# Window attention with a depthwise convolution on eight cores: the convolutions of the last two images divided anew among the engines

### What is the reference?

```python
# layer 0: shifted 7x7 windows, 6 heads of 32 channels
xs = jnp.roll(x, (-SHIFT, -SHIFT), axis=(1, 2))
...
qkv = (xw @ qkv_w + qkv_b).reshape(B, NW, L, 3, NH, HD)
...
attn = jnp.einsum('bwihd,bwjhd->bwhij', q, k)
attn = attn + bias[None, None] + mask[None, :, None]
attn = jax.nn.softmax(attn, axis=-1)
out = jnp.einsum('bwhij,bwjhd->bwihd', attn, v).reshape(B, NW, L, C)
out = out @ proj_w + proj_b
...
# layer 1: depthwise 3x3
out = jax.lax.conv_general_dilated(x, w, window_strides=(1, 1), padding='SAME', ..., feature_group_count=C)
return out + b
...
x = x + _L0_conv_ref(_gn(x), ...)
x = x + _L1_conv_ref(_gn(x), ...)
```

### Which lines change?

The same convolutions are computed, by other engines and at other times.

- Image 6, main: VectorE keeps strips 0 to 5. Strips 4 and 5 run in one piece at the end of their slots (8, 2) and (8, 3) instead of between the attention operations. The last 15 rows go to TensorE in portions of 4, 4, 4 and 3 rows, placed in slots (8, 0) to (8, 2).
- Image 6, tail: ScalarE and GpSimd keep steps 0 and 1; the last 13 rows go to TensorE in portions of 5, 5 and 3 rows.
- Image 7, main: 32 rows in four pieces of eight on VectorE, two pieces at a time with their operations alternating; 25 rows on TensorE in portions of 9, 9 and 7 rows at the end.
- Image 7, tail: steps 0, 1 and 3 on ScalarE and GpSimd, step 2 whole on VectorE, at its end.
- ScalarE makes all diagonals: those of image 6 in slots (7, 6), (7, 7) and (8, 0), those of image 7 after the schedule.
- The padding of image 7: VectorE pads `x1m`, GpSimd `x1t`.
- In slot (8, 1) the transposes come ahead of the projection, and `o_lows` comes earlier. In the last slots the sums for the statistics go to `psO` instead of `psR`.

```diff
-MAIN_DRAIN, TAIL_DRAIN = 6, 2
+EARLY_MAIN, EARLY_TAIL = 6, 2
+PIECES, PIECE_ROWS = 4, 8
+LAST_STEPS, VECTOR_STEP = (0, 1, 3), 2
...
+        def main_streamed(n, r):
+            return 0 <= n < IMAGES - 1 and not (n == IMAGES - 2 and r >= EARLY_MAIN)
+
+        def tail_streamed(n, r):
+            return 0 <= n < IMAGES - 1 and not (n == IMAGES - 2 and r >= 2 * EARLY_TAIL)
...
+        EARLY = pieces(IMAGES - 2, False, EARLY_MAIN * MAIN_STEP, MAIN_ROWS - 2, 4)
+        EARLY += pieces(IMAGES - 2, True, EARLY_TAIL * TAIL_STEP, TAIL_ROWS - 2, 5)
+        LATE = pieces(IMAGES - 1, False, PIECES * PIECE_ROWS, MAIN_ROWS - 2, 9)
+        JOBS = EARLY + LATE
...
 # TensorE
+            def convolve(k):
+                img, is_tail, row, nrows = JOBS[k]
...
+                if k == len(EARLY):
+                    pe.wait_ge(edges_main, 5)
+                if k >= 2:
+
+                    pe.wait_ge(drain_out, k - 1)
+                for i, tap in enumerate(TAPS):
+                    if k == len(EARLY):
+                        pe.wait_ge(diag_late, i + 1)
...
+                if (n, r) == (IMAGES, 1):
+                    transpose_probs(*o)
...
-                if live(*o):
+                if live(*o) and (n, r) != (IMAGES, 1):
                     transpose_probs(*o)
+                if n == IMAGES and r in (0, 2):
+                    convolve(3 * r // 2)
...
+                if n == IMAGES and r == 3:
+                    convolve(4)
...
+                if n == IMAGES and r < 2:
+                    convolve(r + 1)
...
+            for k in range(5, len(JOBS)):
+                convolve(k)
 # ScalarE
+                if n == IMAGES and r in (1, 2, 3):
+                    evict_job(r)
...
+            def evict_job(k):
+                img, is_tail, row, nrows = JOBS[k]
+
+                act.wait_ge(drain_conv, k + 1)
...
+            def first_tap_of_piece(p):
+                if p == 0:
+
+                    act.wait_ge(edges_main, 5)
+                    act.wait_ge(gn[1], GN[1] * IMAGES)
+                    act.wait_ge(conv_m, 8 * STRIPS_DONE)
+                    act.wait_ge(pt_out, ALL)
...
+            first_tap_of_piece(0)
+            first_tap_of_piece(1)
+            evict_job(5)
+            diagonals(last, False, 0, 9)
+            products(last, 0, 0)
+            first_tap_of_piece(2)
+            first_tap_of_piece(3)
+            evict_job(6)
+            products(last, 0, 1)
+            products(last, 0, 2)
+            products(last, 0, 3)
+            products(last, 2, 0)
+            evict_job(7)
+            products(last, 2, 1)
+            products(last, 2, 2)
+            products(last, 2, 3)
+            evict_job(8)
+            for share in range(SHARES):
+                products(last, 6, share)
+            evict_job(9)
 # GpSimd
             schedule(slot)
+            tail_edges()
+            for q in LAST_STEPS:
+                for share in range(SHARES):
+                    add_products(IMAGES - 1, 2 * q, share)
 # VectorE
-                conv = streamed(*c, MAIN_DRAIN)
+                conv = main_streamed(*c) and (n, r) not in ((IMAGES, 2), (IMAGES, 3))
...
-                if c == (IMAGES - 1, 0):
-                    tail_diagonals()
...
+                if (n, r) == (IMAGES, 3):
+                    main_edges()
+                if main_streamed(*c) and not conv:
+                    for i in range(1, 9):
+                        convolve(*c, i)
...
+            def main_edges():
...
+                dve.wait_ge(gn[1], GN[1] * (IMAGES - 1) + 6)
...
+            def convolve_pair(pair):
+                n, base = IMAGES - 1, 8 * STRIPS_DONE + 16 * pair
+                for i in range(1, 9):
+                    for p in (2 * pair, 2 * pair + 1):
+                        k = 2 * (i - 1) + p % 2
...
+                        if i == 1:
+
+                            dve.wait_ge(conv_start, STRIPS_DONE + p + 1)
+                        else:
+
+                            dve.wait_ge(conv_m, base + k - 1)
...
+            def convolve_tail():
+                n, q = IMAGES - 1, VECTOR_STEP
...
             schedule(slot)
+            for pair in range(PIECES // 2):
+                convolve_pair(pair)
+            convolve_tail()
```

More of the change, by code:

```diff
@@ L172, in swin_conv_kernel @@
         bias_table = sem("bias_table")
-        diag_main = sem("diag_main")
-        diag_tail = sem("diag_tail")
+        diag_early = sem("diag_early")
+        diag_late = sem("diag_late")
+        edges_main = sem("edges_main")
+        edges_tail = sem("edges_tail")
+        conv_t = sem("conv_t")
         drain_conv = sem("drain_conv")
@@ L288, in swin_conv_kernel, with made @@
         LAST_STEP = IMAGES * STEPS - 1
+        def made(n, r):
+            if n == IMAGES - 1:
+                return STEPS_DONE + LAST_STEPS.index(r // 2)
+            return step(n, r)
+        STRIPS_DONE = (IMAGES - 2) * STRIPS + EARLY_MAIN
+        STEPS_DONE = (IMAGES - 2) * STEPS + EARLY_TAIL
         def closes(n, r):
@@ L299, in gidx, with pieces, job_bank, job_y @@
             return n * STRIPS + r
[L303 to L316, removed]
+        def pieces(img, is_tail, first, end, size):
+            return [(img, is_tail, row, min(size, end - row)) for row in range(first, end, size)]
+        EARLY = pieces(IMAGES - 2, False, EARLY_MAIN * MAIN_STEP, MAIN_ROWS - 2, 4)
+        EARLY += pieces(IMAGES - 2, True, EARLY_TAIL * TAIL_STEP, TAIL_ROWS - 2, 5)
+        LATE = pieces(IMAGES - 1, False, PIECES * PIECE_ROWS, MAIN_ROWS - 2, 9)
+        JOBS = EARLY + LATE
+        def job_bank(k):
+            return psR[:, k % 2, 0:JOBS[k][3] * WW]
+        def job_y(k):
+            img, nrows = JOBS[k][0], JOBS[k][3]
+            base = img % NX * XS + (9 * 128 if img == IMAGES - 2 else 0)
+            base += sum(j[3] for j in JOBS[:k] if j[0] == img) * WW
+            return Xm[:, base:base + nrows * WW]
+        def diagonal(img, is_tail, tap):
+            base = (img - 1) % NX * XS + (9 * is_tail + tap) * 128
             return Xm[:, base:base + 128]
+        def piece_bank(p):
+            return psC[:, 0, 0:PIECE_ROWS * WW] if p == 0 else psS[:, p - 1, 0:PIECE_ROWS * WW]
         def schedule(slot):
@@ L354, in slot @@
                 cn, cr = stage(n, r, LAG_TAIL)
-                if cr % 2 and streamed(cn, cr, 2 * TAIL_DRAIN):
+                if cr % 2 and tail_streamed(cn, cr):
                     q = cr // 2
@@ L369, in _, with store_job, store_pieces, store_step @@
             schedule(slot)
-            for k, (is_tail, row, rows, _) in enumerate(drain_list):
+            def store_job(k):
+                img, is_tail, row, nrows = JOBS[k]
                 sp.wait_ge(drain_out, k + 1)
-                dst = (y_tail if is_tail else y_main)[IMAGES - 1, :, row * WW:(row + rows) * WW]
-                sp.dma_start(dst, drain_y(k)).then_inc(drain_stored, 16)
+                dst = (y_tail if is_tail else y_main)[img, :, row * WW:(row + nrows) * WW]
+                sp.dma_start(dst, job_y(k)).then_inc(drain_stored, 16)
+            def store_pieces(pair):
+                for p in (2 * pair, 2 * pair + 1):
+                    sp.wait_ge(conv_m, 8 * STRIPS_DONE + 16 * pair + 15 + p % 2)
+                    sp.dma_start(y_main[IMAGES - 1, :, p * PIECE_ROWS * WW:(p + 1) * PIECE_ROWS * WW],
+                                 ym[:, p % 2, 0:PIECE_ROWS * WW]).then_inc(stored[p % 2], 16)
+            def store_step(q):
+                if q == VECTOR_STEP:
+                    sp.wait_ge(conv_t, 8)
+                else:
+                    sp.wait_ge(conv_p, 8 * (made(IMAGES - 1, 2 * q) + 1))
+                sp.dma_start(y_tail[IMAGES - 1, :, q * TAIL_STEP * WW:(q * TAIL_STEP + tail_rows(q)) * WW],
+                             yt[:, q % 2, 0:tail_rows(q) * WW]).then_inc(stored_t[q % 2], 16)
+            for k in range(len(EARLY) + 1):
+                store_job(k)
+            store_step(0)
+            store_pieces(0)
+            store_job(len(EARLY) + 1)
+            store_step(1)
+            store_pieces(1)
+            store_job(len(EARLY) + 2)
+            store_step(VECTOR_STEP)
+            store_step(3)
             for b in range(2):
[L376 to L379, removed]
+                for sems, count in ((stored, STRIPS_DONE + PIECES), (stored_t, STEPS_DONE + STEPS)):
+                    sp.wait_ge(sems[b], 16 * len(range(b, count, 2)))
+            sp.wait_ge(drain_stored, 16 * len(JOBS))
         @block.tensor
@@ L530, in averages @@
                 last.then_inc(averaged[k], 1)
+            def convolve(k):
+                img, is_tail, row, nrows = JOBS[k]
+                if k == 0:
+                    pe.wait_ge(v_out, 2 * ALL)
+                    pe.wait_ge(qk_out, 4 * ALL)
+                    pe.wait_ge(fixed, FIX * (IMAGES - 1))
+                    pe.wait_ge(taken[0], 2 * IMAGES)
+                    pe.wait_ge(diag_early, 9)
+                if (img, is_tail) == (IMAGES - 2, True):
```

(141 more changed lines are left out.)

14 lines of the change are left out of this document (6 added, 8 removed).

### Where does the old version spend its time?

The page is one execution under the profiler, slowest core; times in us unless marked ns, Lnnn a source line. Parts: engine busy times, 40 slices in busy tenths (PEclk is TensorE's granted clock), DMA queues, the critical chain, the costliest instruction groups (busy, mean ns, idle before and its releaser), DMA issues.

```text
span 971.7 us, 36665 instructions; the slowest of 8 cores (960.9 to 971.7 us)
## 1 busy us (share of the span) xinstructions
PE 861.1 (89%) x15696; PEld 699.3 (72%) x15696; DVE 796.6 (82%) x1288; ACT 720.3 (74%) x1339; POOL 688.5 (71%) x943
## 2 busy tenths in 40 slices
PE   0799998999999999999999999999999999995282
PEld 0678887887778777887778777877777887874141
DVE  3166565579989899889989899989988899988896
ACT  0576665678978798878977897879977898875452
POOL 0544543567878787887878877888778788887662
PEclk9999998999989999999999999999999999998586
DMA  7600003000040004000040004000000000000112
GB/s 171 183 4 2 3 3 102 3 3 19 29 128 20 26 29 127 30 18 29 27 120 30 18 28 128 29 26 20 29 20 28 25 29 28 26 22 29 50 42 76
DMA packets 18162, 42.72 MB, mean 44 GB/s; under 512 B 2896, under 2 KB 15440, under 8 KB 17104
## 3 DMA queue, kind: packets, MB, share of 16 engines
q1 hardware_dynamic: 16400, 39.00, 12.7%
q10 hardware_dynamic: 1600, 1.37, 0.6%
HBM read 20.64 MB, written 19.73 MB: 42 GB/s over the span
## 4 chain that ended last, share of the span: by engine, by line
PE 28%; POOL 26%; DVE 20%; issue 12%; ACT 10%; POOLq 0%; DVEq 0%; ACTq 0%
PE psR L391 12%; DVE psC L1190 11%; POOL yt L882 8%; PE psO L391 7%; POOL P L860 6%; POOL sT L853 5%; PE psS L412 4%; PE psS L452 3%; POOL xts L869 2%; PE psO L469 2%; ACT prod L742 2%; ACT PT L698 1%; ACT psC L718 1%; DVE sT L1068 1%; ACT P L689 1%
## 5 line engine op out<-in xcount | busy, mean ns | idle before, releaser
L1190 DVE SCALAR_TENSOR_TENSOR psC<-x1m,weff,psC 128x392 f32<-128x392 f32 (+1 forms) x434 | 268.7, 619 | 20.0 <-ACT psC L718 15.8
L882 POOL TENSOR_TENSOR yt<-yt,prod 128x448 f32<-128x448 f32 (+1 forms) x240 | 252.2, 1055 | 39.5 <-ACT prod L742 17.4
L853 POOL TENSOR_TENSOR sT<-sT,mx 128x392 f32<-128x392 f32 x192 | 156.5, 843 | 114.8 <-DVE mx L1075 114.4
L860 POOL TENSOR_TENSOR P<-P,rc 128x392 f32<-128x392 f32 x192 | 157.6, 850 | 69.1 <-DVE rc L1090 68.6
L391 PE MATMUL psR<-xn,wm 128*128 128x400 f32 x384 | 168.0, 519 | 7.3 <-ACT qm L664 3.3
L391 PE MATMUL psO<-om,wm 128*128 128x392 f32 x256 | 119.7, 551 | 23.9 <-DVE ots L1097 23.3
L742 ACT ACTIVATE prod<-x1t,weff 128x448 f32<-128x448 f32 (+1 forms) x240 | 139.0, 629 | 2.1 <-POOL yt L882 0.9
L391 PE MATMUL psR<-wm,xn 128*128 128x192 f32 x512 | 137.5, 351 | 2.6 <-ACT km L667 1.6
L1068 DVE TENSOR_TENSOR sT<-psS,BM 128x1176 f32<-128x1176 f32 x64 | 88.3, 1380 | 56.8 <-PE psS L412 56.7
L1083 DVE TENSOR_REDUCE sm<-P 128x24 f32<-128x1176 f32 x64 | 88.1, 1377 | 52.5 <-ACT P L689 50.9
L391 PE MATMUL psR<-xts,wth 128*128 128x400 f32 x192 | 129.4, 674 | 0.0
(11 more groups left out here) (112 smaller groups left out, 1860.7 us busy)
## 6 DMA issues: line engine op xcount, KB each, us to landing
Xm<-in_x SPq DMA_DIRECT2D x7, 1568.0 KB, 8.7
out<-ym SPq DMA_DIRECT2D x55, 196.0 KB, 1.9
Xt<-in_x SPq DMA_DIRECT2D x16, 392.0 KB, 10.7
out<-yt SPq DMA_DIRECT2D x23, 224.0 KB, 2.2
Xm<-in_x SPq DMA_DIRECT2D x2, 784.0 KB, 12.6
out<-ym SPq DMA_DIRECT2D x7, 224.0 KB, 2.0
out<-yt SPq DMA_DIRECT2D x7, 140.0 KB, 1.8
out<-Xm SPq DMA_DIRECT2D x2, 224.0 KB, 2.3
```

What stands on the lines that cost most here:

```text
L853: TT(v, v, per_window(mx[:, u, :]), ALU.subtract).then_inc(centred, 1)
L860: TT(v, v, per_window(rc[:, u, :]), ALU.mult).then_inc(probs, 1)
L882: TT(acc, acc, product(q, i), ALU.add).then_inc(conv_p, 1)
L1190: v_.scalar_tensor_tensor(out=out, in0=v, scalar=weff[:, n % 2, 0, tap:tap + 1], in1=acc, op0=ALU.mult, op1=ALU.add).then_inc(conv_m, 1)
```

### How fast was the old version?

| what | value |
|---|---|
| time, median of 2 runs | 971.05 us (970.3 to 971.8) |
| profiled execution: its time | 973.79 us |
| its span, slowest core | 971.7 us (cores 960.9 to 971.7) |
| PE, DVE, ACT, POOL busy | 89%, 82%, 74%, 71% of the span |
| main convolution on DVE, `psC<-x1m,weff,psC` | x434, mean 619 ns |
| tail sums on POOL, `yt<-yt,prod` | x240, mean 1055 ns |
| tail products on ACT, `prod<-x1t,weff` | x240, mean 629 ns |
| store of a tail step, `out<-yt`, issue to landing | 2.2 us |
| busy in 910 to 920 us: PE, DVE, ACT, POOL | 1.87, 8.78, 4.43, 8.23 us |
| granted TensorE clock in 910 to 920 us | 0.50 |

### Did it help?

Run time went down by 1.7%.

The changed kernel takes 954.99 us (median of 9 runs) beside 972.98 us for the kernel before (median of 8 runs). The ratio is 0.9826, with a 95% interval of 0.9806 to 0.9847: 1.7% faster. The profiled execution has a span of 958.8 us on its slowest core; the spans of its cores go from 946.7 to 958.8 us.

What follows compares the result with a forecast made beforehand. It took the kernel before as bound by VectorE alone from about 908 us. After the change GpSimd ends near 953.5 us, and about 4.6 us more gives 958 us in the trace; predicted 957.5 us, range 949 to 965 us.

Steps and rivals of the forecast that it cites:

- The end passes to GpSimd: After the attention: VectorE ends near 947 us instead of 967.1 us, GpSimd's sums for image 7 end near 953.5 us.
- TensorE's late portions: Image 7's main rows on TensorE at the end: 22 us from about 920 us, hidden behind the other engines.
- The wait that it saw ahead of the last tail step: GpSimd before step 3 of image 7, sharing its yt half with step 1: store and first tap bare, about 3.5 us.
- Statistics and padding value: Image 7, last attention slots: queues behind tail products gone, statistics close at about 902 us, mfill ready at 910.5 us.
- the strongest way against it: TensorE portions in attention slots at half clock delay last projection and mfill 10 us or more; about 973 us; no own chance.
- VectorE's pieces: Image 7 on VectorE after strip 5: 32 operations of 448 columns at about 0.70 us, nine at 0.73 us.
- The tail behind the last operation: From the last operation to the end of the kernel: about 4.6 us, as before.

### Why was the prediction right, and which of its terms were not?

The forecast was 957.5 us, with "within 2%" as the likeliest outcome; measured were 955.0 us and a gain of 1.7%. The mechanism was the one it gave, and the sum came out 2.5 us too high. As a gain, it forecast 13.5 us; the stretch from the last softmax sums to the end (the last stretch, a median of the cores) became 15.7 us shorter, and the times about 18 us.

**Main cause.** Before, VectorE was the end (its last operation was done at 967.06 us, GpSimd's at 955.29 us): after the attention it had two strips of image 6, nine diagonals and six strips of image 7 in a row. The change takes the two strips, 12.6 us, to TensorE, which does them between the matmuls of the last attention slots, where it had idle time. With these two strips put back on VectorE alone, the last stretch grew from 73.18 to 85.79 us, by 12.6 us, and the time was 970.4 us. The kernel before takes 88.87 us there. So 12.6 of the 15.7 us gained in this stretch hang on the two strips, and everything else of the change together is worth 3.1 us as long as they are there.

**The end passes to GpSimd: right.** The chain it named was padding value, VectorE's last strip of image 6, ScalarE's first taps, eviction and diagonals, products, GpSimd's sums. Counted from the last softmax sums (882.75 us in the trace before), it put the end of GpSimd's sums at 70.75 us; measured were 70.83 us. In the trace that is 956.46 us; VectorE's last operation ended at 946.72 us and TensorE's late portions at 946.83 us. With strip 5, the last of image 6 that VectorE keeps, put ahead of the padding, where VectorE is idle for 4.24 us, the last stretch became 3.4 us shorter, all of it passed on to the end. The wait that it saw ahead of the last tail step, with nothing else running beside it in GpSimd (about 3.5 us, measured 3.2 us), was real: with that step in the other half of the buffer `yt` the stretch became 3.35 us shorter.

**Statistics and padding value: sum right, one reason wrong.** From the last softmax sums it put the statistics at 19.25 us (18.4 us measured, to the end of that operation) and the padding value at 27.75 us (28.0 us measured). Its reason was that the queues behind tail products were gone and 8.5 us would lie between the two; there were 9.5 us. One queue is left: TensorE has the first group sums at 905.17 us, but ScalarE takes the average from them only at 909.92 us, behind the first tap of strip 5 of image 6 (`psC<-x1m`, idle 5.11 us before it), and that tap waits until VectorE is done with strip 4. These 4.75 us are half of the 9.5 us, so 8.5 us was not the length of this path without queues. That the sum still came out within 0.3 us is luck: two terms missed by about 1 us each and cancelled. A kernel that takes the average ahead of the tap was not tried.

**The clock: the strongest way against it did not come, and its sign was the other one.** The fear was that TensorE's portions in the attention slots would run at half clock and delay the last projection. These are the windows of the kernel before (core 1) and of the changed kernel (core 5), busy time of PE, PEld, DVE, ACT and POOL, then the granted clock:

```profile
890.00:900.00 10.00, 6.26 (x118) 4.84 (x116) 7.50 (x15) 5.28 (x9) 4.76 (x6) 0.84 0.12 45
900.00:910.00 10.00, 2.98 (x11) 2.12 (x9) 8.04 (x20) 3.07 (x6) 4.62 (x5) 0.67 0.05 20
```

```profile
890.00:900.00 10.00, 9.08 (x137) 7.61 (x136) 7.39 (x14) 5.66 (x11) 7.42 (x7) 1.00 0.07 23
900.00:910.00 10.00, 9.19 (x49) 7.42 (x48) 8.59 (x22) 1.80 (x5) 0.26 (x1) 1.00 0.12 44
920.00:930.00 10.00, 7.76 (x11) 3.35 (x12) 9.24 (x16) 10.00 (x23) 3.63 (x4) 0.66 0.30 103
```

On that core the granted clock was 1.00 (2.4 GHz) in every 10 us from 870 to 920 us, where the kernel before had means of 0.50 (1.2 GHz) to 0.84 from 880 to 930 us, its TensorE busy for 1.9 to 6.3 us of each 10 us. With eight ninths of the four early main portions left out, the clock fell to 0.67 and 0.83 in the windows around the last projection, and the statistics closed 2.35 us later. The Trainium skill, in "TensorE: Matmul & The Clock Gate" under "What's actually happening", says that the throttled state is the default and activity releases it; this trace agrees. The late portions did start slowly: behind a wait of 3.28 us for their diagonals the window from 920 us had 0.66, and they took 24.6 us from 922.2 us, where the forecast had 22 us from about 920 us. They still ended 9.6 us ahead of GpSimd.

**VectorE's pieces: mis-sized, without effect.** It took 0.70 us for an alternating operation of 448 columns; 14 of them took 8.37 us, 0.59 us each from start to start. With the pieces one after the other VectorE ended 5.1 us later against GpSimd, and the last stretch changed by 0.14 us.

**The tail behind the last operation: the step that failed.** It carried over 4.6 us from the kernel before and got 2.35 us. The ends of the store queue, before (core 1, last operation done at 967.06 us) and after (core 5, at 956.46 us):

```profile
961.05 6.37 SPq L352 DMA_DIRECT2D out<-ym  x2
967.46 1.92 SPq L373 DMA_DIRECT2D out<-Xm  x4
```

```profile
953.86 0.33 SPq L402 DMA_DIRECT2D out<-Xm  x1
954.24 2.58 SPq L415 DMA_DIRECT2D out<-yt  x2
```

Before, the last store of VectorE's strip was followed in the queue by four stores of the TensorE portions, which had been ready for some us (their last eviction ended at 963.7 us); now only the last step's own store is left. As GpSimd's end was forecast within 0.1 us, this term is the 2.2 us by which the forecast of the last stretch was too high, and so most of the 2.5 us in the time. That the order of the stores is the cause is read from these rows and was not tried by itself.

**Not tried.** The statistics close 3.9 us earlier than before. The portions in the slots account for 2.35 us of it, and the transposes placed ahead of the projection for 0.14 us. The other 1.4 us fit the three convolution operations of 0.6 us that stood ahead of the close and now stand behind it, but no run moved these alone. Nor were the nine diagonals, the ten rows of image 7 or the tail steps of image 6 put back by themselves, so what each adds to the 3.1 us is open; nor were the two moves that shortened the stretch tried together.

### What carries over to other kernels?

When one engine is the end, follow the work that is taken from it to the next engine that would be the end, and add that one's start, its sums and its bare waits: here this gave the time within 3 us. A duration "from the last operation to the end" belongs to what lies in the store queue, and must be counted anew when the stores change. An engine's idle wait in the middle of the last chain is worth what fits into it: two moves of a few lines, each by itself, took 3.4 us from the last stretch, one by putting a strip into a wait of 4.24 us, the other by removing a wait of 3.2 us with another buffer half.

### What was not expected of the hardware?

- TensorE work that is of no use to the waiting chain can speed it up: the last projection took about 2.2 us from its first to its last matmul with full portions ahead of it, where the granted clock was 1.00, and about 3.9 us with one ninth of them, where it was 0.83 over the window.
- Two independent chains on VectorE alternate at 0.59 us an operation, one chain runs at 0.72 us (7 operations in 5.04 us), for the same 448 columns, though each operation is listed with 0.68 us. The Trainium skill, in "VectorE: DVE Perf Modes" under "The DRAIN you can't avoid", says that the next operation waits for the pipeline to empty, and that eight `tensor_copy` with a semaphore after each took as long as with one after the last. Here, where each operation of a chain also reads what the one directly ahead of it wrote, the measurement decides: it cost about 0.13 us more than in alternation. Whether the wait or the shared accumulator costs it, no run separates.
- From a common point in the last slots the eight cores of the changed kernel need the same time to the end within 0.4 us (0.7 us before), while within one execution they arrive there up to 17 us apart (869 to 886 us in the kernel with the two strips put back). The traces settle what the times, with a spread of 1 to 12 us among the runs of a kernel, leave open.
